# A graph attention layer on eight cores: the scale column and the scaled column factors on GpSimd instead of VectorE

### Which function is being tuned?

```
h = x @ W.T + b_W                                  # x: 8192 x 128
e = (h @ a1)[:, None] + (h @ a2)[None, :] + b_a
e = where(e > 0, e, 0.2 * e)
attention = softmax(where(adj > 0, e, -9e15), axis=1)   # adj: 8192 x 8192, int32
out = layernorm(x + attention @ h)
```

### What was edited?

GpSimd runs a loop over ranges 1 to 8: it writes the scale column as soon as the range of x has landed, and multiplies when ScalarE's exponentials are there. VectorE keeps both steps for the first half group only, with semaphores of their own. `product` now waits for GpSimd's two semaphores.

```
         @block.gpsimd
         ...
+            pool.wait_ge(tops_step, 3)
+            pool.wait_ge(tops_done, 1)
+            for r in range(1, GROUPS + 1):
+
+                lo, hi = RANGES[r]
+                pool.wait_ge(x_in[r], 16)
+                nc.gpsimd.tensor_copy(x_all[:, lo:hi, D:DA].rearrange("p t a -> p (t a)"), tops[:, 4:5].to_broadcast([P, hi - lo])).then_inc(top_col, 1)
+                pool.wait_ge(v_exp, 2 * (r + 1))
+                nc.gpsimd.tensor_scalar(vk[:, :, lo:hi], v[:, :, lo:hi], tops[:, 5:6], W_TOP, ALU.mult, ALU.mult).then_inc(vk_done, 1)
...
             def sum_of_squares(g):
-                act.wait_ge(top_col, g + 2)
+                act.wait_ge(first_col, 1)
+                act.wait_ge(top_col, g + 1)
...
-            def column_scales(r):
-
-                lo, hi = RANGES[r]
-                if r == 0:
-                    dve.wait_ge(tops_step, 3)
-                nc.vector.tensor_copy(x_all[:, lo:hi, D:DA].rearrange("p t a -> p (t a)"), tops[:, 4:5].to_broadcast([P, hi - lo])).then_inc(top_col, 1)
+            def first_scales():
+
+                hi = RANGES[0][1]
+                dve.wait_ge(tops_step, 3)
+                nc.vector.tensor_copy(x_all[:, 0:hi, D:DA].rearrange("p t a -> p (t a)"), tops[:, 4:5].to_broadcast([P, hi])).then_inc(first_col, 1)
                 dve.wait_ge(tops_done, 1)
-                dve.wait_ge(v_exp, 2 * (r + 1))
-                nc.vector.tensor_scalar(vk[:, :, lo:hi], v[:, :, lo:hi], tops[:, 5:6], W_TOP, ALU.mult, ALU.mult).then_inc(vk_done, 1)
+                dve.wait_ge(v_exp, 2)
+                nc.vector.tensor_scalar(vk[:, :, 0:hi], v[:, :, 0:hi], tops[:, 5:6], W_TOP, ALU.mult, ALU.mult).then_inc(first_vk, 1)
...
             def product(q):
 
-                dve.wait_ge(vk_done, range_of(q) + 1)
+                dve.wait_ge(top_col, range_of(q))
+                dve.wait_ge(vk_done, range_of(q))
...
-                if p in SCALES_AT and p < 4:
-                    column_scales(SCALES_AT[p])
                 if p in PRODUCT_AT:
                     product(PRODUCT_AT[p])
                 column_scores(SCORES_AT[p])
-                if p in SCALES_AT and p >= 4:
-                    column_scales(SCALES_AT[p])
```

More of the change, by code:

```diff
@@ L157, in gat_rows @@
             "s2_done", "first_top", "tops_ps", "tops_step", "tops_done"))
+        first_col, first_vk = sem("first_col"), sem("first_vk")
         v_exp, vk_done, hi_done, lo_done, top_col = (sem(n) for n in ("v_exp", "vk_done", "hi_done", "lo_done", "top_col"))
@@ L217, in gat_rows @@
         LOW_AT.update({2 * q - 1: q for q in range(3, QUADS)})
-        SCALES_AT = {1: 1, 3: 2, 5: 3, 7: 4}
-        SCALES_AT.update({(r - 1) * PPG - 5: r for r in range(5, GROUPS + 1)})
-        FACTORS_AT = SCALES_AT
+        FACTORS_AT = {1: 1, 3: 2, 5: 3, 7: 4}
+        FACTORS_AT.update({(r - 1) * PPG - 5: r for r in range(5, GROUPS + 1)})
         def on_scalar(p):
@@ L680, in first_product @@
                 lo, hi = k * PAIR, (k + 1) * PAIR
-                dve.wait_ge(top_col, 1)
-                dve.wait_ge(vk_done, 1)
+                dve.wait_ge(first_col, 1)
+                dve.wait_ge(first_vk, 1)
                 x_times_v(prod[:, 0, lo:hi, :, :], lo, hi).then_inc(first_prod, 1)
             def product(q):
-                dve.wait_ge(vk_done, range_of(q) + 1)
+                dve.wait_ge(top_col, range_of(q))
+                dve.wait_ge(vk_done, range_of(q))
                 if q == 2:
@@ L789, in range_flag @@
                 nc.vector.scalar_tensor_tensor(flags[:, 0:1], ranges[:, 5:6], HEADROOM * HEADROOM, ranges[:, 6:7], ALU.is_gt, ALU.max).then_inc(range_step, 1)
-            column_scales(0)
+            first_scales()
             first_product(0)
```

### What did one profiled run look like?

The page is one execution under the profiler, slowest core; times in us unless marked ns, Lnnn a source line. Parts: engine busy times, 40 slices in busy tenths (PEclk is TensorE's granted clock), DMA queues, the critical chain, the costliest instruction groups (busy, mean ns, idle before and its releaser), DMA issues.

```text
span 154.8 us, 4203 instructions; the slowest of 8 cores (154.0 to 154.8 us)
## 1 busy us (share of the span) xinstructions
PE 138.4 (89%) x1621; PEld 125.0 (81%) x1621; DVE 138.2 (89%) x372; ACT 130.0 (84%) x178; POOL 1.1 (1%) x10
## 2 busy tenths in 40 slices
PE   5999895979989499999999999999999999999620
PEld 1887684968888489999999999999999999999410
DVE  4357999999999999999999999999999999777880
ACT  3249998997987999999999999997999999536650
POOL 2000000000000000000000000000000000000000
PEclk9999999999999869999999999999999999999975
DMA  4899999999999999999999999999996000000111
GB/s 71 171 372 329 330 290 348 336 337 303 334 334 342 339 343 309 336 347 330 326 339 354 335 332 345 345 335 339 316 351 237 21 0 0 4 2 17 39 55 47
DMA packets 7513, 38.84 MB, mean 251 GB/s; under 512 B 832, under 2 KB 2112, under 8 KB 3520
## 3 DMA queue, kind: packets, MB, share of 16 engines
q1 hardware_dynamic: 7488, 38.51, 75.4%
HBM read 37.98 MB, written 0.52 MB: 249 GB/s over the span
## 4 chain that ended last, share of the span: by engine, by line
PE 59%; DVE 8%; issue 1%; ACT 1%; DVEq 0%
PE psum L528 30%; PE psum L526 28%; DVE edge L723 1%; DVE y L877 1%; DVE masks L728 1%; DVE parts L708 1%; DVE prod L674 1%; PE psum L565 1%; DVE stats L882 1%; DVE masks L733 1%; PE psum L561 0%; DVE mv L887 0%; ACT scaled L424 0%; DVE scrap L647 0%; DVE mv L892 0%
## 5 line engine op out<-in xcount | busy, mean ns | idle before, releaser
L526 PE MATMUL psum<-parts,masks 128*128 128x258 f16 x512 | 119.4, 275 | 6.5 <-DVE masks L733 3.5
L528 PE MATMUL psum<-parts,masks 128*128 128x129 f16 x1024 | 119.5, 223 | 0.0
L528 PEld LDWEIGHTS psum<-parts,masks 128*128 128x128 fp8e4 x1024 | 100.6, 98 | 7.2
L350 ACT ACTIVATE sign<-s_row,s_neg 128x1024 int8<-128x1024 f32 x63 | 68.4, 1134 | 0.0
L526 PEld LDWEIGHTS psum<-parts,masks 128*128 128x128 fp8e4 x512 | 50.8, 99 | 8.3 <-issue 4.2
L723 DVE TENSOR_SCALAR edge<-adj_ring 128x1024 uint8<-128x1024 int32 (+1 forms) x31 | 27.6, 889 | 0.0
L728 DVE SCALAR_TENSOR_TENSOR masks<-edge,sign 128x512 uint32<-128x512 uint32 (+1 forms) x33 | 22.1, 668 | 1.0 <-ACT edge L368 0.2
L733 DVE SCALAR_TENSOR_TENSOR masks<-edge,masks 128x512 uint32<-128x512 uint32 (+1 forms) x33 | 22.0, 667 | 0.3
L368 ACT ACTIVATE edge<-adj_ring,half 128x1024 int8<-128x1024 int32 x19 | 21.5, 1133 | 0.0
L674 DVE TENSOR_TENSOR prod<-x_all,vk 128x1032 f32<-128x1032 f32 (+1 forms) x17 | 19.7, 1161 | 0.2
L708 DVE TENSOR_TENSOR parts<-prod,parts 128x1032 f16<-128x1032 f32 x15 | 18.3, 1223 | 0.0
(11 more groups left out here) (93 smaller groups left out, 73.1 us busy)
## 6 DMA issues: line engine op xcount, KB each, us to landing
adj_ring<-adj_t SPq DMA_DIRECT2D x31, 1024.0 KB, 21.5
x_all<-x_groups SPq DMA_DIRECT2D x7, 516.0 KB, 23.6
adj_ring<-adj_t SPq DMA_DIRECT2D x2, 512.0 KB, 8.6
x_all<-x_groups SPq DMA_DIRECT2D x2, 258.0 KB, 4.5
out<-o SPq DMA_DIRECT2D x8, 64.0 KB, 1.6
par<-params SPq DMA_DIRECT2D x1, 128.0 KB, 20.1
par<-params SPq DMA_DIRECT2D x1, 66.0 KB, 2.0
```

The source lines that it names most:

```text
L350: nc.scalar.activation(sign[:, p % SIGN_RING, k * R:(k + 1) * R], s1_row[:], ACT.Sign, bias=s2_neg[:, t:t + 1], scale=-1.0).then_inc(sign_ ...
L526: nc.tensor.matmul(acc_pos(b), mask(0), part(0, 0, PARTS), start=(t == 0), stop=(t == TILES - 1), skip_group_check=True)
L528: last = nc.tensor.matmul(acc_neg(b), mask(1), part(1, lo, lo + DA), start=False, stop=(t == TILES - 1 and lo > 0), skip_group_check=True)
```

### How long did it take before?

| | |
|---|---|
| median of the timed runs | 156.73 us |
| the profiled execution's own time | 156.66 us |
| span of its slowest core | 154.8 us |
| TensorE (PE) busy | 138.4 us, 89% |
| VectorE (DVE) busy | 138.2 us, 89% |
| ScalarE (ACT) busy | 130.0 us, 84% |
| GpSimd (POOL) busy | 1.1 us, 1% |
| exponentials times inverse scale (L670), 9 | median 225 ns each |
| scale into the last column (L667), 9 | median 166 ns each |

### What was predicted before the run?

TensorE was taken to starve for VectorE before 60 us (at most 6.4 us to win) and set the pace afterwards. Of 1.3 us from early ranges, about 1.0 us was kept: 156.73 - 1.0 = 155.7 us, range 154.7 to 156.9 us.

### Did it help?

New time over old: 0.9934, so faster.

The kernel takes 155.91 us after the change and 156.97 us before it, medians of 14 runs each, taken side by side (155.33 to 157.05 and 156.48 to 157.49). The ratio is 0.9934, with a 95% interval of 0.9914 to 0.9953: 0.5 to 0.9% faster. All eight cores became shorter or stayed within their scatter: spans of 152.6 to 154.1 us against 154.0 to 154.8 us.

What follows compares the result with a forecast made beforehand.

Steps and rivals of the forecast that it cites:

- that the four late ranges lie where TensorE sets the pace and give nothing: Last four of eight ranges, after TensorE's last early wait: 1.3 us off VectorE there counts for nothing.
- The early ranges: Four ranges before TensorE's last early wait: 4 x 0.33 = 1.3 us at most, about 1.0 us counted as kept.
- The lowered clock as a bonus: Between 50 and 60 us: a shorter last wait may spare part of the 0.83 clock, up to another 1 us.
- GpSimd delivers in time: First moved range: exponentials done at 18.61 us, VectorE's product at 20.66 us, leaving 2.05 us for one instruction and a handover.
- The way to the other side, GpSimd and VectorE in each other's way: Memory access: four early products some 0.5 us later, TensorE's waits up 2 us or less, about 158 us; slower by over 0.5%: 0.12.

### Why the time came out close to the forecast, and which step was wrong

**The main cause.** VectorE, which makes the masks, works from the first one to the last one almost without a pause, so its total work sets when the last mask is ready, and TensorE's last products have to wait for it. All of VectorE's waits between 16 and 131 us on core 1 before the change, in one row:

```profile
DVE masks L728 <- ACT edge L368: 0.2, 1, 0.2
```

The change takes two small steps, the scale column and the scaled factors, off VectorE in eight ranges of column tiles: four early ones, before 50 us, and four late ones, between 65 and 110 us. In total the last mask came 1.52 us earlier after the first product (115.14 to 113.62 us), and the stage from the first to the last product fell from 127.85 to 126.32 us. With only the four early ranges moved the stage fell by 0.70 us (time 0.9959 of the time before, 95% interval 0.9943 to 0.9975), with only the four late ones by 0.79 us (0.9950, 0.9933 to 0.9967), with all eight, on the same chip as the halves, by 1.53 us (0.9926, 0.9907 to 0.9945). The halves add up. And the last mask is what the end hangs on: over the profiles of the kernel before, the change and its parts, and the two kernels told below (GpSimd's work doubled, ScalarE made lighter), the stage ends 12.70 to 12.72 us after the start of the last mask on all 48 cores without a lowered clock, though the mask itself comes between 113.6 and 115.3 us after the first product.

**The step that failed: that the four late ranges lie where TensorE sets the pace and give nothing.** They gave half of the gain. The forecast read it from "TensorE 20.00 of 20.00 us busy" between 60 and 80 us, where VectorE stood at 20.00 as well. TensorE does run at its own pace there, but only on a store of finished masks, and on a core that kept its clock that store is used up near 130 us. TensorE's waits on core 1 before, from 57 to 143 us:

```profile
PE psum L526 <- ACT wt L412: 0.4, 1, 0.4
PE psum L526 <- DVE masks L733: 0.2, 1, 0.2
```

From start to start, the two products concerned come 0.64 and 0.46 us after the one before, where 0.11 us is the usual step: 0.88 us of pause, of which the late ranges gave back 0.79 us. The second wait is for VectorE's last mask itself. The first, for ScalarE's scaling of W, follows VectorE in good part, as ScalarE waits for VectorE's products on the way: 0.92 us near 104 us before, and 0.35 us with the late ranges moved. The row of the kernel before, and under it the one of the kernel with the late ranges moved:

```profile
104.85 1.07 ACT L363 CAST parts<-prod 128x1032 f16<-128x1032 f32 x1 [0.92 <-DVE prod L674]
```

```profile
104.31 1.07 ACT L377 CAST parts<-prod 128x1032 f16<-128x1032 f32 x1 [0.35 <-DVE prod L690]
```

Taking 3.0 us of ScalarE's own work away ended the first wait, but TensorE then waited 0.5 us for the last mask instead: the stage became only 0.25 us shorter, and the time no better (1.0014 of the time before, 0.9994 to 1.0033).

The late gain is nearly used up by this change. With all eight ranges moved, the product that needs the last mask starts 0.18 us after the one before it (129.66 to 129.84 us on core 1), so only some 0.07 us of pause is left there for a still faster VectorE; this is an estimate from these rows.

**Why the profile of before hid it.** The page showed core 2, the slowest, and this core was one of three (0, 2 and 5) on which TensorE ran for a while at the lower of its two clock levels, 1.2 GHz, right after its wait of 1.95 us for a mask at 52.9 us:

```profile
52.00:58.00 6.00, 5.08 (x46) 4.48 (x47) 6.00 (x18) 6.00 (x7) 0.00 (x0) 0.72 1.02 340
```

A mean of 0.72 over 6 us is a loss of 6 x 0.28 = 1.7 us. It made TensorE late enough never to wait near 130 us, so on that core TensorE did look like the limit. Yet these cores' stage, 127.96 us, is only 0.11 us longer than that of the other five: the time lost to the clock was there to lose. The waits of any of the other five cores show the wait at the end.

**The early ranges: right in kind, too large in size.** The forecast was that TensorE's early waits shrink by what VectorE saves there, 4 x 0.33 = 1.3 us at the most and 1.0 us as kept. With only these ranges moved, TensorE's waits from after the first product to 60 us fell from 5.8 to 5.1 us on core 1, and the stage by the same 0.70 us. The 0.33 us per range was read at the second half group and holds for the next range too (28.87 to 29.20 us). In the other six, where the next instruction makes edge flags or a mask and does not use the new factors, it starts 0.21 to 0.22 us after the copy, as in these rows of core 2 before:

```profile
40.56 0.17 DVE L667 COPY x_all<-tops 128x8 f32<-128x8 f32 x1
40.64 0.23 DVE L670 TENSOR_SCALAR vk<-v,tops 128x16 f32<-128x16 f32 x1
40.77 0.68 DVE L723 TENSOR_SCALAR edge<-adj_ring 128x1024 uint8<-128x1024 int32 x1
```

The early four thus save 2 x 0.33 + 2 x 0.21 = 1.08 us and all eight 2 x 0.33 + 6 x 0.21 = 1.92 us of VectorE's time. From the 1.92 us go 0.18 us for GpSimd's interference, measured alone, and some 0.2 us that VectorE newly waits for ScalarE's edge flags (0.4 us in all after, 0.2 before); 1.54 us are left, against 1.52 us measured at the last mask. The new wait belongs to the early half: with only the early ranges moved VectorE waits 0.4 us as well, with only the late ones 0.2 us.

**The lowered clock as a bonus: wrong as the forecast put it.** A gain of up to 1 us on top was thought possible. On the cores that had it before, its end was worth 0.11 us. It does count once VectorE is faster: with the late ranges alone moved, the one core with the lowered clock had a stage of 127.98 us and the other seven about 127.05 us, a cost of 0.93 us.

**GpSimd delivers in time: right.** Its factor for the first moved range was done 1.31 us before the product that needs it, and no wait of VectorE for GpSimd's columns or factors shows in the trace after.

**The way to the other side, GpSimd and VectorE in each other's way: not in that size.** With GpSimd doing the same work beside an unrelieved VectorE the last mask came 0.18 us later and the time did not move (156.85 against 156.62 us, 1.0011 of the time before, 0.9991 to 1.0031). The Trainium skill, "Perfetto Trace Analysis", section "Optimizing Scalar/DVE Operations", warns that moving work between VectorE and GpSimd might not help, as the two share a read port. Here it did help: GpSimd's work took back 0.18 us of the 1.92 us.

**The total.** 155.7 us was forecast and 155.91 us came, a gain of 1.06 us where 1.0 was counted. That the number came out is luck, as the errors offset each other: 0.3 us less from the early ranges, 0.8 us more from the late ones, and of the 1.5 us by which the stage can shrink about 0.5 us did not reach the slowest core in that series. In the profiled execution after, three cores waited for adjacency blocks that landed late, and their stages are 126.83, 127.52 and 127.75 us. That fits the missing 0.5 us, though only one execution of that series was profiled. The slowest of all, core 5, was one of them:

```profile
DVE edge L732 <- DMA adj_ring<-adj_t: 1.2, 1, 1.2
```

In the profile of the whole change taken with the two halves no core shows such a wait, and the gain there was 1.35 us (155.24 against 156.59 us). No core waited for a block in the profile before either. Whether the faster VectorE itself brings these waits about, by asking for its blocks 1.5 us sooner, was not tried and stays open. A faster VectorE is not the only way to them: with GpSimd's work doubled, one core's ScalarE waited 0.4 us for blocks, and with ScalarE lightened three waited 0.8 to 0.9 us. Over all seven profiles, six of the ten cores whose first product came before 14.7 us waited for a block, and two of the other 46, so cores that run ahead met late blocks more often.

### What carries over to other kernels?

Where two engines are both full, ask which of them ever waits for the other: the one without waits sets the end, and work taken off it counts wherever in the stretch it lies, also after the last early wait of its consumer, until the consumer runs at its own pace to the end (here after some 0.9 us of late work). Read the waits of several cores, since the slowest one can be late for a reason of its own that hides the common limit. A step that the saturated engine does between two others costs the distance from start to start (0.21 to 0.33 us here), not the sum of its instructions' durations (0.40 us), and that distance differs by place.

### What did the hardware show beyond that?

GpSimd's multiplication of 128 x 16 elements takes 0.28 us in the three early ranges of that size, but up to 1.61 us in the late ones, on core 5 after the change. VectorE, then GpSimd on the timeline:

```profile
61.11 0.69 DVE L737 SCALAR_TENSOR_TENSOR masks<-edge,sign 128x512 uint32<-128x512 uint32 x1
61.39 1.61 POOL L328 TENSOR_SCALAR vk<-v,tops 128x16 f32<-128x16 f32 x1 [15.90 <-ACT v L350]
61.72 1.22 DVE L732 TENSOR_SCALAR edge<-adj_ring 128x2048 uint8<-128x2048 int32 x1
```

It ends at 63.00 us, just after VectorE's edge flags at 62.94 us, and those take 1.22 us as they do without GpSimd (at 101.85 us on core 1 before): GpSimd pays for the meeting, and VectorE hardly. The Trainium skill, "SBUF — State Buffer", section "Who interferes with whom", says that when VectorE runs in a mode that uses both port pairs, whichever of the two issues first holds the shared pair for its whole instruction and the other is blocked. That GpSimd ends 0.06 us after the edge flags fits this; which of the two issued first, and in which mode VectorE ran, the rows do not show. No wait of VectorE for these factors shows, so the delay cost nothing here.

TensorE's clock fell to 1.2 GHz for some 3.4 us (1.7 us lost at half speed) after its wait of 1.95 or 1.96 us at 52 us on 8 of 32 core profiles, those of the four kernels in which that wait kept its length. In the 24 core profiles with the early ranges moved, where the wait was 1.74 or 1.75 us, it never did. That the shorter wait is the reason is not shown.
